# AFT block with gated feed-forward: reciprocal of the softmax denominator by logarithm and exponential, sigmoid by tanh, and the order of the work around it

### What does this kernel compute?

```python
emb = layernorm(x) + ctx
q, k, v = emb @ wq + bq, emb @ wk + bk, emb @ wv + bv
ew = exp(w - max_w)                     # w = pos_bias inside a band of 64 tokens, 0 outside
ek = exp(k - max over tokens of k)
num, den = ew @ (ek * v), ew @ ek
y = sigmoid(q) * num / den
a = layernorm(y @ wo + bo + emb) * gamma + beta
z = layernorm(relu(a @ w1 + b1) @ w2 + b2 + a) * gamma + beta
x = x + tanh(g_xattn) * z
n = layernorm(x)                        # n_prev is n shifted by one token
xr, xk = mu_r * n + (1 - mu_r) * n_prev, mu_k * n + (1 - mu_k) * n_prev
out = x + tanh(g_ffn) * sigmoid(xr @ W_r.T) * (square(relu(xk @ W_k.T)) @ W_v.T)
```

### What was edited?

From the third sequence on (`FIRST_LOG = 2`) the reciprocal of den is no longer one instruction of VectorE. ScalarE writes exp(-ln(2 den)) into y (`guess`), and VectorE does one Newton step on it, in two instructions for each half of the channels, with PSUM pair 0 as scratch (`inverse`). The gate is tanh((q + bq) / 2) in place of exp(-(q + bq)), and VectorE multiplies 1 + tanh by the inverse (`gate_inverse`); the product with num (`make_y`) is as before. A one-column logarithm right behind the gate (`choose_log`) selects ScalarE's function table early. TensorE waits for `gate_inverse` before it writes pair 0 again.

The orders also change. On VectorE `mix_r` stands right behind `mix_k`, `head_stats` ahead of `turn_key_squares`, `hidden_low(b, 2)` ahead of `square`, and at the step's end the final norm and its transposes stand ahead of `hidden_low(i, 0)` and `hidden_low(i, 1)` (`hidden_low(i, 1)` alone in the second step). On GpSimd `y_low` waits for both `mix_k` and `mix_r`, and `x_plus_beta` comes last. On ScalarE `emb_high` and the final norm come earlier, `tanh_r` later, and `scaled_copies` waits for less before its first copies.

```diff
-        neg_bq = sb("neg_bq", DC)
+        neg_bq, half_bq = sb("neg_bq", DC), sb("half_bq", DC)

 ...
-        held = sb("held", 1)
+        held, log_held = sb("held", 1), sb("log_held", 1)

 ...
+        log_done, guess_done, inverse_done = sem("log_done"), sem("guess_done"), sem("inverse_done")

 ...
+
+        FIRST_LOG = 2
+
+        def logs(n):
+
+            return DC * (n - FIRST_LOG)

 ...
                     first_step(i, p)
                     return
-                if a > 0:
-                    pool.wait_ge(norm_done["fin"], TT * (a + 1))
+                pool.wait_ge(norm_done["fin"], TT * (a + 1))
                 ev_low(i)
                 if has(d):
 ...
                 if has(d):
                     emb_plus_bo(d, 1 - p)
-                x_plus_beta(b)
-                pool.wait_ge(xk_done, DC * (a + 1))
+                pool.wait_ge(xr_done, DC * (a + 1))
                 y_low(pool, i)
                 xk_low(pool, a)
 ...
                 stats("mid", i)
                 sq_low(pool, a)
-                scale_a(i, p)
                 if has(e):
                     make_emb(pool, e, p)
+                scale_a(i, p)
+                x_plus_beta(b)
                 if has(d):
                     ek_low(pool, d)
 ...
                 dve.wait_ge(den_read, DC * n + c + 1)
                 dve.reciprocal(tile(y, c, T), tile(y, c, T)).then_inc(recip_done, 1)
+
+            def inverse(n, c):
+
+                if c == 0:
+                    dve.wait_ge(hid_lo_done, 2 * (NQ * (n - 1) + 1))
+                dve.wait_ge(guess_done, logs(n) + c + 1)
+                dve.scalar_tensor_tensor(out=bank(0, c), in0=bank(1, c), scalar=-2.0, in1=tile(y, c, T),
+                                         op0=ALU.mult, op1=ALU.mult).then_inc(den_read, 1)
+                dve.wait_ge(den_read, DC * n + c + 1)
+                dve.scalar_tensor_tensor(out=bank(0, c), in0=bank(0, c), scalar=2.0, in1=tile(y, c, T),
+                                         op0=ALU.add, op1=ALU.mult).then_inc(inverse_done, 1)
+
+            def gate_inverse(n):
+
+                for c in range(DC):
+                    dve.wait_ge(inverse_done, logs(n) + c + 1)
+                    dve.wait_ge(exp_q_done, DC * n + c + 1)
+                    dve.scalar_tensor_tensor(out=tile(y, c, T), in0=tile(gate_q, c, T), scalar=1.0, in1=bank(0, c),
+                                             op0=ALU.add, op1=ALU.mult).then_inc(recip_done, 1)
             def make_y(n):
 ...
             hidden_low(0, 0)
             keep_values(1, 3)
-            dve.wait_ge(act_const, 3)
+            dve.wait_ge(act_const, 4)
             dve.tensor_tensor(bias_rows, bias_rows, beta_t, ALU.add).then_inc(dve_const, 1)
             dve.tensor_scalar(gamma_t, gamma_t, gates[:, 0:1], None, ALU.mult).then_inc(dve_const, 1)
 ...
                 a_square_low(dve, i)
                 finish_x1(b)
+                keep_values(d)
                 fin_stats(b)
                 turn_emb_squares(e, p)
-                keep_values(d)
                 weigh_values(d)
                 sums_low(d, 0)
                 hidden_low(i, 0)
-                hidden_low(i, 1)
                 normalise_fin(b)
                 turn_fin_squares(b)
+                hidden_low(i, 1)
             def step(i, p):
 ...
                     first_step(i, p)
                     return
-                gate_den(i, 0)
-                gate_den(i, 1)
-                recip(i, 0)
+                inverse(i, 0)
+                inverse(i, 1)
                 sums_low(i, 1)
-                recip(i, 1)
+                gate_inverse(i)
                 make_y(i)
                 mix_k(a)
+                mix_r(a)
                 if has(d):
                     key_max(d)
-                mix_r(a)
+                if has(e):
+                    head_stats(e)
                 if has(d):
                     turn_key_squares(d)
-                if has(e):
-                    head_stats(e)
                 attention_sum(i, p)
+                hidden_low(b, 2)
                 square(a)
-                hidden_low(b, 2)
                 normalise_mid(i)
                 if not is_last(i):
                     turn_mid_squares(i)
+                if has(d):
+                    sum_keys(d)
                 hidden_low(b, 3)
                 gate_ffn(a)
-                make_out(a)
-                if has(d):
-                    sum_keys(d)
                 if has(e):
                     turn_emb_squares(e, p)
+                make_out(a)
                 if is_last(i):
                     a_low(i)
 ...
                     sums_low(d, 0)
                     weigh_values(d)
-                hidden_low(i, 0)
-                hidden_low(i, 1)
                 normalise_fin(b)
                 if not is_last(i):
                     turn_fin_squares(b)
+                hidden_low(i, 0)
+                hidden_low(i, 1)
             run_steps(dve, step)
 ...
                     after(act, y_lo_done, n)
                 else:
-                    act.wait_ge(den_read, DC * n)
+                    act.wait_ge(recip_done, DC * n)
                 for c in range(DC):
                     act.activation(tile(ek_of(n), c, T), bank(src, c), ACT.Exp, bias=kbias[:, c:c + 1]).then_inc(ek_done, 1)
 ...
                     act.wait_ge(ek_summed, DC * (n + 1))
                 for c in range(DC):
+                    if n >= FIRST_LOG:
+                        act.activation(tile(gate_q, c, T), bank(src, c), ACT.Tanh, bias=half_bq[:, c:c + 1], scale=0.5
+                                       ).then_inc(exp_q_done, 1)
+                        continue
                     act.activation(tile(gate_q, c, T), bank(src, c), ACT.Exp, bias=neg_bq[:, c:c + 1], scale=-1.0
                                    ).then_inc(exp_q_done, 1)
+
+            def choose_log():
+
+                act.wait_ge(ident_set, 5)
+                act.activation(log_held, eps_col[:, 0:1], ACT.Ln)
+
+            def guess(n):
+
+                for c in range(DC):
+                    act.wait_ge(den_done, DC * n + c + 1)
+                    act.activation(tile(y, c, T), bank(1, c), ACT.Ln, scale=2.0).then_inc(log_done, 1)
+                for c in range(DC):
+                    act.wait_ge(log_done, logs(n) + c + 1)
+                    act.activation(tile(y, c, T), tile(y, c, T), ACT.Exp, scale=-1.0).then_inc(guess_done, 1)
             def ek_high(n):
 ...
             def scaled_copies(n):
                 act.wait_ge(vec_landed, 16)
-                act.wait_ge(emb_lo_done, most(n + 4, BATCH))
                 after(act, sq_lo_done, n)
                 after(act, gated_done, n)
                 scaled_copy(n, xk, C_MUK, mu_k_done)
+                act.wait_ge(emb_lo_done, most(n + 4, BATCH))
                 scaled_copy(n, xr, C_MUR, mu_r_done)
 ...
             act.wait_ge(vec_landed, 16)
             act.activation(neg_bq, vec[:, C_BQ:C_BQ + DC], ACT.Copy, scale=-1.0).then_inc(act_const, 1)
+            act.activation(half_bq, vec[:, C_BQ:C_BQ + DC], ACT.Copy, scale=0.5).then_inc(act_const, 1)
             act.activation(gates[:, 0:1], vec[:, C_GX:C_GX + 1], ACT.Tanh).then_inc(act_const, 1)
             act.activation(gates[:, 2:3], vec[:, C_GF:C_GF + 1], ACT.Tanh).then_inc(act_const, 1)
 ...
                 normalise("mid", i, res)
                 a_high(i)
+                act.wait_ge(act_const, 2)
                 exp_q(d, 2)
+                choose_log()
+                ek_high(d)
                 hidden_high(i, 0)
-                ek_high(d)
                 sums_high(d, 0)
                 hidden_high(i, 1)
 ...
                     first_step(i, p)
                     return
+                guess(i)
                 sums_high(i, 1)
                 turned_copy(a)
 ...
                 y_high(i)
                 mixed_high(a)
+                mixed_r_high(a)
                 if has(d):
                     exp_keys(d)
-                mixed_r_high(a)
                 hidden_high(b, 2)
                 relu_k(a)
-                tanh_r(a)
+                if has(e):
+                    normalise("head", e, x_in)
                 square_high(a)
                 normalise("mid", i, res)
+                tanh_r(a)
                 hidden_high(b, 3)
-                if has(e):
-                    normalise("head", e, x_in)
                 if has(d):
                     ek_high(d)
 ...
                 if has(d):
                     exp_q(d, 2)
+                    choose_log()
+                    sums_high(d, 0)
                 hidden_high(i, 0)
-                if has(d):
-                    sums_high(d, 0)
-                hidden_high(i, 1)
+                if has(e):
+                    emb_high(e)
+                normalise("fin", b, x1)
                 if has(d):
                     ev_high(d)
-                normalise("fin", b, x1)
-                if has(e):
-                    emb_high(e)
```

(4 more changed lines are left out.)

### What does the profiler show before the change?

How to read it: one execution, slowest core, us unless ns; L and a number is a source line. 1 busy time by engine, 2 the same in 40 slices (tenths; PEclk the granted TensorE clock), 3 DMA queues, 4 the chain that set the end, 5 groups by cost and what they waited for, 6 DMA issues and landing times.

```text
span 485.7 us, 8079 instructions
## 1 busy us (share of the span) xinstructions
PE 444.5 (92%) x2884; PEld 402.3 (83%) x2884; DVE 422.8 (87%) x761; ACT 255.7 (53%) x406; POOL 282.0 (58%) x224
## 2 busy tenths in 40 slices
PE   8989989898879999799979999799997998999985
PEld 7879778887769898698969998698977997997975
DVE  4997879899996999789997999959997989589887
ACT  3681643635446445556366265374367255528453
POOL 2574746626876468583976648674677334754521
PEclk9999989999989999799998999799999999899999
DMA  8731210246224730337214651326203312011002
GB/s 263 259 130 61 93 45 2 65 156 182 86 90 127 203 110 5 130 99 217 86 45 131 179 138 43 128 92 182 88 1 130 99 56 76 1 45 43 3 1 88
DMA packets 44217, 48.27 MB, mean 99 GB/s; under 512 B 8592, under 2 KB 40336, under 8 KB 44176
## 3 DMA queue, kind: packets, MB, share of 16 engines
q1 hardware_dynamic: 43088, 46.18, 30.7%
q10 hardware_dynamic: 1088, 1.57, 1.0%
HBM read 31.29 MB, written 16.45 MB: 98 GB/s over the span
## 4 chain that ended last, share of the span: by engine, by line
PE 30%; DVE 29%; issue 17%; POOL 11%; ACT 7%; DMA 4%; SPq 1%; DVEq 0%; POOLq 0%; ACTq 0%
PE ps L1727 29%; DVE y L920 5%; DVE hid_lo L1068 3%; DVE xr L991 2%; DVE res L850 2%; POOL xk_lo L238 1%; POOL ek_lo L238 1%; DVE st_head L770 1%; DMA out_sb<-fin_room 1%; POOL a_rows L611 1%; DVE neg_kmax L794 1%; DVE norm L969 1%; DMA fin_room<-xk 1%; DVE norm L858 1%; DVE xk L864 1%
## 5 line engine op out<-in xcount | busy, mean ns | idle before, releaser
L1727 PE MATMUL ps<-w_hi,hid_hi 128*128 128x256 f32 x248 | 61.2, 283 | 0.8 <-issue 0.5
L1727 PE MATMUL ps<-w_lo,hid_hi 128*128 128x256 f32 x248 | 60.8, 282 | 0.0
L1530 ACT ACTIVATE hid_hi<-ps,b 128x512 fp32r<-128x512 f32 x60 | 37.7, 680 | 32.7 <-PE ps L1727 32.6
L1727 PE MATMUL ps<-a_hi,w_hi 128*128 128x512 f32 x128 | 51.5, 402 | 2.6 <-DVE hid_lo L1068 2.4
L920 DVE RECIPROCAL y<-y 128x512 f32<-128x512 f32 x16 | 53.5, 3346 | 0.3
L1727 PE MATMUL ps<-a_hi,w_lo 128*128 128x512 f32 x128 | 50.9, 398 | 0.0
L1068 DVE SCALAR_TENSOR_TENSOR hid_lo<-ps,neg_b,hid 128x512 fp32r<-128x512 f32 x60 | 41.4, 742 | 8.5 <-ACT hid L1536 8.5
L1727 PEld LDWEIGHTS ps<-w_hi,hid_hi 128*128 128x128 f32 x248 | 46.7, 188 | 1.7 <-issue 1.2
L238 POOL TENSOR_TENSOR ek_lo<-y,ek_hi 128x1024 fp32r<-128x1024 f32 x13 | 31.3, 2404 | 27.3 <-ACT ek_hi L1506 15.3
L1727 PEld LDWEIGHTS ps<-w_lo,hid_hi 128*128 128x128 f32 x248 | 46.7, 188 | 0.3
L1727 PE MATMUL ps<-w_hi,ev_hi 128*128 128x256 f32 x104 | 31.4, 328 | 16.4 <-DVE res L1028 14.9
(11 more groups left out here) (268 smaller groups left out, 1388.4 us busy)
## 6 DMA issues: line engine op xcount, KB each, us to landing
x_in<-in_x SPq DMA_DIRECT2D x8, 512.0 KB, 4.3
emb<-in_ctx SPq DMA_DIRECT2D x8, 512.0 KB, 4.0
x_beta<-in_x SPq DMA_DIRECT2D x8, 512.0 KB, 4.5
out<-out_sb SPq DMA_DIRECT2D x7, 512.0 KB, 3.8
mid_room<-hid SPq DMA_DIRECT2D x6, 512.0 KB, 2.6
hid<-mid_room SPq DMA_DIRECT2D x24, 128.0 KB, 2.8
key_room<-norm SPq DMA_DIRECT2D x6, 512.0 KB, 2.6
y<-key_room SPq DMA_DIRECT2D x24, 128.0 KB, 2.8
```

What stands on the lines that cost most here:

```text
L1530: act.activation(tile(hi, b, T), bank(relu_pair(n, q), b), ACT.Relu, bias=b1[:, m:m + 1]).then_inc(hid_hi_done, 1)
L1727: return pe.matmul(o, s, m, start=start, stop=stop, skip_group_check=True)
```

### How long did it take before?

| | |
|---|---|
| time, median of 3 runs | 486.75 us (486.12 to 488.56) |
| time of the profiled execution | 487.41 us |
| span of the profiled execution | 485.7 us |
| TensorE matmul busy | 444.5 us (92%) |
| VectorE busy | 422.8 us (87%) |
| ScalarE busy | 255.7 us (53%) |
| GpSimd busy | 282.0 us (58%) |
| mean granted TensorE clock | 0.97 |
| chain that ended last | PE 30%, DVE 29%, issue 17%, POOL 11%, ACT 7%, DMA 4% |

### Did it help?

The edit saved 3.1% of the run time.

| | before | after |
|---|---|---|
| time, median | 486.61 us (486.12 to 488.56, 4 runs) | 471.93 us (470.19 to 473.24, 4 runs) |
| time of the profiled execution | 487.41 us | 471.39 us |
| span | 485.7 us | 469.7 us |
| mean granted TensorE clock | 0.97 | 0.986 |
| attention_sum, first to seventh start | 87.87 to 416.09: 328.2 us | 87.64 to 393.73: 306.1 us |

The ratio is 0.9689 with a 95% interval of 0.9646 to 0.9732: the kernel became faster by 14.7 us. The last rows of the table split that: the loop gained 22.1 us, of which 13.0 are time in which TensorE stood and 9.1 are busy time, and the end lost 6.4.

A forecast was written before the change was run, and what follows sets the result against it. TensorE was taken to bound the steps, losing 25 us to waits for `attention_sum` and the low clock behind them. About 20 of these were expected back: 486.75 - 20 = 467 us, range 459 to 481.

The forecast's parts named there:

- The bound: In the steps: TensorE bounds them, busy nearly throughout except while it waits up to 3.4 us for VectorE's `attention_sum`.
- the pool of 25 us: TensorE's waits for `attention_sum` plus work lost at low clock: four steps are 23 us, a shorter wait makes 25.
- the row of 11.7 us: Profile row cited for TensorE's waits for `attention_sum`: 11.7 us in four waits, up to 3.4 us each.
- 4 to 6 us earlier: End of VectorE's `attention_sum` in a step, against a TensorE wait of 3.4 us, so wait and low clock go.
- The term of the reciprocal: VectorE before `attention_sum`: two reciprocals out, four instructions in, 4.1 us a step saved; first guess perhaps about 1 us late.
- mostly in its idle time: ScalarE: 2.7 us more work a step and table changes, claimed to fall mostly where ScalarE is idle.
- The term of the mixing: VectorE's two mixing instructions on xr, beside GpSimd's low parts: those now wait for `mix_r`, giving up to 3 us more.
- What is given back: Of 25 us about 20 expected: steps without the wait run into the next, on hidden low parts or GpSimd's later start.
- The way to be slower: Guess, table changes and later low parts each cause TensorE gaps above 3 us with low clock: 496 us; slower 0.09.

### Why was the prediction right, and which steps of it missed?

**The main cause.** TensorE used to stand up to 3.4 us in a step until VectorE had added the attention's output to the embedding, and then ran at half clock. The wait is gone because VectorE gets there 4.5 us earlier, and 3.4 of these are order, not the reciprocal: before, its two mixing instructions on xr took 4.30 us and those on xk 2.27 beside GpSimd's work, now each pair takes 1.41. The kernel before with two edits on GpSimd alone, which keep its work off these instructions, ran at 0.9799 of its time (477.49 us against 488.0). With `mix_r` moved too it ran at 0.9741 (476.23 us against 489.7); the intervals of the two overlap. All orders without the logarithm gave 0.9813, with the loss in the last step that is told below, and the logarithm with its Newton step without the orders 0.9958, where the interval reaches 1.0002. The whole change is at 0.9689.

**The bound, and the pool of 25 us: right.** The forecast was that this wait and the low clock behind it hold up to 25 us. From the first to the seventh `attention_sum` the kernel became shorter by 22.1 us (328.2 to 306.1): TensorE stood 13.0 us less there, and was busy 9.1 us less for the same matmuls. The waits for `attention_sum`, 14.9 us in five, are gone, so they and the clock come to 24.0 us. The forecast named 11.7 us in four waits and then counted four full ones and a short one; the row of 11.7 us holds three full ones and the short one, and the fourth full one, of 3.1 us, lies ahead of its stretch. So the sum was right for the kernel and did not follow from the row. The clock cost 0.6 of what the waits did (9.1 to 14.9); 2.5 to 3.4, so 0.7, had been reckoned. That the busy time came back as time of the kernel is argued from this sum; no run changed the clock alone.

`attention_sum` was to end 4 to 6 us earlier in VectorE's order; it is 4.5. The terms behind it were 4.1 less 1, and 3; they measured 1.1 and 3.4. So that the number fell into its range is partly luck: one term was a third of what was reckoned, and the wait went because 4.5 is still more than 3.4.

**The term of the reciprocal: mis-sized.** It was put at 4.1 us a step, less about 1 us for a late first guess. Measured, the way from VectorE being free to y went from 9.7 to 8.6 us: 1.1 us. VectorE's own instructions became 3.8 us shorter, close to what was reckoned, but it stands 2.12 us for the guess, then 0.66 us for num, 2.8 in place of 1. A part of the 2.12 us is a load of a function table between ScalarE's logarithm and exponential, in ScalarE's timeline of the changed kernel:

```profile
223.55 1.06 ACT L1457 ACTIVATE y<-ps 128x512 f32<-128x512 f32 x2
224.63 1.28 ACT L1460 ACT_TABLE_LOAD   x1
225.92 1.15 ACT L1460 ACTIVATE y<-y 128x512 f32<-128x512 f32 x2
```

The forecast had these loads "mostly in its idle time"; the one behind `choose_log` is, this one is not. But it is not what keeps y back: in all six such steps VectorE stands 0.65 us for num after the inverse is done, and TensorE reaches num by work without a gap:

```profile
224.60 7.24 PE ps L1773 x57
```

The last of this work completes num, and VectorE goes on at 231.86 us. Without the load VectorE would have stood longer for num instead; that is an estimate from these rows, no run left the load out. What the forecast missed is thus the second input of y: however short the way to the inverse, y cannot come before num. ScalarE's 30.0 us more are 5.0 in each of six steps, 2.6 of them loads and 2.4 work, where 2.7 of work was reckoned.

By the Trainium skill, page "ScalarE: Activation LUTs", section "Table sets: the hidden batching unit", ln followed by exp needs one load, as one set has both. Here the trace shows a second one a step, and the measurement decides. The same page gives about 1283 ns as the length of a load, in its section "What ACT_TABLE_LOAD costs"; the 1.28 us of the trace agree.

**The term of the mixing: right, and the larger one.** "Up to 3 us more" was forecast for `mix_r` kept off GpSimd; from 4.30 to 1.41 us it was 2.9 us (undisturbed the pair needs 1.41, not 1.25). The 0.9 us of `mix_k` (2.27 to 1.41) came on top and had not been counted. The prediction gave it as the second reason and the reciprocal as the first; the runs turn them round. The Trainium skill, page "SBUF — State Buffer", section "SBUF: two separate sides", has a port pair that VectorE and GpSimd share as an exclusive lock, held for a whole instruction, which VectorE needs when it has two SBUF inputs. The trace agrees: the instructions on xk and xr have two such inputs, and in the kernel before one took 2.89 us in place of 0.74 and ended 0.5 us behind GpSimd's. Reciprocals beside GpSimd's work, with one input, kept their 3.34 us.

**What is given back: the size nearly right, the place not seen.** Some 5 us were expected back in the steps, from the hidden layer's low parts now behind the final norm, or from GpSimd. The waits for those low parts did rise, from 3.0 us in two before to 7.6 in nine, the longest 2.2, and those for low parts that GpSimd makes (`ek_lo`) from 0.5 to 2.8. But other waits became shorter, so that in all TensorE stood only 1.9 us longer in the steps outside the wait for `attention_sum` (9.8 to 11.7). The loss is 6.4 us in the last step alone, where that norm waits for its statistics and TensorE has nothing else to do: it stood 6.0 us, and its clock was 0.56 from 425 to 430 us, with the end of the wait in it. With the old order in the last step alone the wait was 0.9 us and the kernel took 467.88 us, 0.9572 of the time before. So the forecast of 467 us for the change was 5 us low.

**The way to be slower did not come.** Guess, loads and low parts hold TensorE for no new gap above 2.2 us in the loop, since the guess falls into a time when TensorE has the values' sums and the hidden layer to do.

**What stays open.** Alone, the logarithm has no gain clear of noise (0.9958, up to 1.0002); it is worth some 1% on top of the orders (0.9813 against 0.9689). The second is in part clock: TensorE was busy 443.2 us without it and 437.0 with it, and the mean granted clock was lower in every execution without it. Why it fell more often there no run shows; the waits ahead of the falls were 2.4, 1.2 and 1.8 us, and the change has waits of 2.2, 1.3 and 1.5 us with the clock at 1.00. What the moves of order beside those of `mix_r` and GpSimd bring each was not tried.

### What carries over to other kernels?

Compare one instruction's shortest and longest time before shortening it: where equal instructions take 0.74 and 2.89 us, look at what the other engines do beside the long ones: here GpSimd held them, and an order that keeps the two apart can bring more than cheaper arithmetic. Before pricing a shorter way to a product, look when its other input comes. Moving a piece on one engine alone can leave the collision where it was, so move the work on the other engine. An order that suits the loop has to be looked at again in the last step, where nothing else fills the wait.

### What was not expected of the hardware?

The cost of a wait on TensorE is not in proportion to its length. Behind the waits of 3.3 and 3.4 us in the kernel before the clock fell to half (0.52 in the 3 us behind that of 3.3 us). Behind 2.3 us with `mix_r` moved alone it fell as well (0.50 from 249 to 252 us). Behind a wait of 1.6 us with GpSimd's two edits alone it stayed at 1.00, and in the kernel before behind one of 1.7 us, but with all orders and without the logarithm it fell once behind waits of 1.25 and 0.37 us (0.79 from 176 to 184 us).

The length of the last gap alone does not tell, and nor does the code. The change and the change with the old order in its last step are the same up to that step. In the latter the clock fell behind this wait of 1.3 us:

```profile
112.76 1.17 PE L1778 MATMUL ps<-ew_hi,ek_lo 128*128 128x192 f32 x4 [1.28 <-POOL ek_lo L239]
...
112.00:116.00 4.00, 3.24 (x15) 3.24 (x16) 3.94 (x6) 3.71 (x8) 3.25 (x5) 0.60 0.90 278
```

In the profile of the change the same wait is there (1.29 us, ending at 112.50), a longer one of 2.2 us follows it, and the clock stays at full speed:

```profile
100.00:155.00 55.00, 50.47 (x334) 45.52 (x333) 47.35 (x95) 37.46 (x58) 36.73 (x27) 1.00 0.44 135
```

With the logarithm and the old orders two waits for `attention_sum` of 2.94 us stand in one execution: behind the one that ends at 200.5 us the clock was 1.00 up to 209 us, behind the one that ends at 255.9 us it was 0.72 from 255 to 261 us. And with `mix_r` moved alone, three of ten executions had a mean granted clock of 0.970 to 0.976 and took 487.25 to 490.37 us, the seven others 0.986 to 0.989 and 484.08 to 490.37 us. So one profile shows what a low clock did in its execution, and not what the order of the code will cost in the next.
